# Convolution stage pipelined over image pairs, with two taps in one tile for 20 of 32 filter rows

### What is the reference?

```python
xn = group_norm(x)                        # groups of 4 channels, per image
P = patches3x3(xn)                        # (b, 128*9, 784), zero padding
out = -sum_k |Wc[f, k] - P[b, k, l]|      # "distance": L1, 128 filters, k = 1152
x1 = x + out
y = act_quant(bn(conv3x3(x1, wq1)))       # 7 of 9 taps kept
x2 = act_quant(bn(conv3x3(y, wq2)) + x1)  # written to DRAM
```

### What does the change do?

The distance of a pair is now a list of 268 steps in place of 288. For 20 of the 32 filter rows of each group, the tiles of taps 0 and 1 are one tile: ScalarE writes max(x0 - w0, 0) for tap 0, and VectorE adds max(x1, w1) for tap 1 to it in place, image by image; the constant w1 in the sum of the weights is corrected for that. The other tiles are dealt to VectorE and ScalarE step by step by a running sum of assumed costs. The steps of a pair are written out, and the loop over pairs holds two pairs.

Generators ("tracks") place other work between the steps: the norm of the next pair at steps 60 to 112, the box sums, now on VectorE, from step 130, and x1, convolutions, quantization and result of the last pair at steps 2 to 41. For this, x and its norm have two buffers, x1 has its own tile, and the convolutions write to three more PSUM banks. The zeroing matmuls are gone (the first step starts the sums), and -x + w is folded into the input ahead of time ("shift").

```diff
 
-VEC_SHARE = [3 if r % 2 == 0 else 2 for r in range(32)]
-VEC_TILES = sum(VEC_SHARE); ACT_TILES = 4 * 32 - VEC_TILES
+
+
+MERGED = 20; TAP_A, TAP_B = 0, 1
+FIRST_MERGED = 14
+COST = dict(vec=0.95, act=1.55, merge=1.85)
+
+
+def distance_steps():
+
+    steps = 9 * 32 - MERGED
+    groups = []
+    for g in range(4):
+        rows = range(MERGED)
+        at = {FIRST_MERGED + int((k + g / 4) * (steps - FIRST_MERGED - 6) / MERGED): r for k, r in enumerate(sorted(rows))}
+        assert len(at) == MERGED
+        plain = iter([(t, r) for t in range(TAPS) for r in range(32) if not (r in rows and t in (TAP_A, TAP_B))])
+        groups.append([("merged", TAP_A, at[s]) if s in at else ("plain",) + next(plain) for s in range(steps)])
+    out = []
+    vec = act = 0.0
+    for s in range(steps):
+        if s in EXTRA_VEC: vec += EXTRA_VEC[s]
+        step = [None] * 4
+        for g in range(4):
+            if groups[g][s][0] == "merged":
+                step[g] = groups[g][s] + ("act",); act += COST["act"]; vec += COST["merge"]
+        for g in range(4):
+            if step[g] is None:
+                e = "vec" if vec + COST["vec"] <= act + COST["act"] else "act"
+                if e == "vec": vec += COST["vec"]
+                else: act += COST["act"]
+                step[g] = groups[g][s] + (e,)
+        out.append(step)
+    return out
+
+
+
+AT_X1 = 2
+AT_C1 = [7, 11, 15, 19]
+AT_A1 = [c + 6 for c in AT_C1]
+AT_Q = [c + 8 for c in AT_C1]
+AT_C2 = [22, 24, 30, 32]
+AT_OUT = [c + 5 for c in AT_C2]
...
+
+AT_GN = dict(stats=60, aggr=65, mean=72, dev=78, devs=86, var=92, std=96, xn=104, shift=110)
+
+AT_BOX = [130, 134, 138, 142]; AT_BOX_SUM = 150
+EXTRA_VEC = {AT_X1: 2.6, **{s: 0.8 for s in AT_Q}, **{s + 2: 2.2 for s in AT_OUT}, 62: 2.5, 66: 0.5, 80: 0.6, 93: 0.5, 106: 1.4, 111: 1.1, **{s: 1.9 for s in AT_BOX}}
+DISTANCE = distance_steps()
+NSTEP = len(DISTANCE)
+VEC_UP = []; ACT_UP = []
+for _step in DISTANCE:
+    VEC_UP.append((VEC_UP[-1] if VEC_UP else 0) + sum(2 * (kind == "merged") + (e == "vec") for kind, _, _, e in _step))
+    ACT_UP.append((ACT_UP[-1] if ACT_UP else 0) + sum(e == "act" for _, _, _, e in _step))
 
...
+        def pairs(e, one_pair):
+
+            one_pair(0, 0, True, False)
+            with e.Fori(0, (NP - 2) // 2) as pp:
+                one_pair(2 * pp + 1, 1, False, False, pp)
+                one_pair(2 * pp + 2, 0, False, False, pp)
+            one_pair(NP - 1, 1, False, True)
+
+        def in_step(step, due, tracks):
+            for n, track in enumerate(tracks):
+                while due[n] is not None and due[n] <= step:
+                    due[n] = next(track, None)
+        def run(tracks, body):
+            due = [next(track, None) for track in tracks]
+            body(lambda step: in_step(step, due, tracks))
+            in_step(999, due, tracks)
...
+            def one_pair(p, buf, first, last, pp=None):
+                if not last:
+
+                    wait(sp, s_x1, 4 * p)
+                    wait(sp, s_x, 16 * p + 16)
+                    sp.dma_start(xin2[:, 1 - buf], ai["x"][bass.ds(p + 1, 1)].rearrange("a i c t -> c (a i) t")).then_inc(s_x, 16)
+                if not first: store(p - 1)
+            pairs(sp, one_pair)
+            store(NP - 1)
+
...
+            def tail(d):
+                for c in range(4):
+                    yield AT_C1[c]
+                    if c == 0:
+                        wait(pe, s_x1, 4 * d + 4)
+                        wait(pe, s_accr, 4 * d)
+                    if c == 3: wait(pe, s_a1, 4 * d + 1)
+                    conv(pst[:, c % 3, 0:HALF], wq1, x1p, c // 2, c % 2, s_c1)
+                for c in range(4):
+                    yield AT_C2[c]
+                    if c % 2 == 0: wait(pe, s_q, 4 * d + c + 2)
+                    if c < 3: wait(pe, s_a1, 4 * d + c + 2)
+                    else: wait(pe, s_accr, 4 * d + 1)
+                    conv(pst[:, (c + 1) % 3, 0:HALF], wq2b, xq, c // 2, c % 2, s_c2)
+            def box_sum(p):
+                yield AT_BOX_SUM
+                wait(pe, s_box, p + 1)
                 for ch in range(4):
-                    pe.matmul(acc[:, ch, 0:HALF], zero_bf[:, 0:128], zero_bf[:, 128:128 + HALF], start=True, stop=False, skip_group_check=True)
-                with pe.Fori(0, 3) as dy:
-                    with pe.Fori(0, 3) as dx:
-                        j = 9 * p + 3 * dy + dx
-                        vec = act = 0
-                        for r in range(32):
-                            vec += VEC_SHARE[r]; act += 4 - VEC_SHARE[r]
-
-                            pe.wait_ge(s_tv, j * VEC_TILES + vec)
-                            pe.wait_ge(s_ta, j * ACT_TILES + act)
-                            for ch in range(4):
-                                for g in range(4):
-                                    mm = pe.matmul(acc[32 * g:32 * g + 32, ch, 0:HALF], onehot[:, 31 - r:63 - r], ring[:, r % RING, g, ch * HALF:(ch + 1) * HALF],
-                                                   start=False, stop=False, skip_group_check=True)
-                            mm.then_inc(s_free, 1)
-
-                pe.wait_ge(s_box, p + 1)
-                bx = box[:, :, :, :].rearrange("c i h w -> c (i h w)")
-                for ch in range(4):
-                    mm = pe.matmul(acc[:, ch, 0:HALF], minus_half[:, :], bx[:, ch * HALF:(ch + 1) * HALF], start=False, stop=True, skip_group_check=True)
-                mm.then_inc(s_acc, 1)
-
-                pe.wait_ge(s_x1, p + 1)
-                for im in range(2):
-                    for h in range(2):
-                        for t in KEPT_TAPS:
-                            y, x = t // 3, t % 3
-                            mm = pe.matmul(acc[:, 2 * im + h, 0:HALF], wq1[:, t, :], xn[:, im, y + ROWS * h:y + ROWS * (h + 1), x:x + HW],
-                                           start=(t == KEPT_TAPS[0]), stop=(t == KEPT_TAPS[-1]))
-                        mm.then_inc(s_c1, 1)
-                for im in range(2):
-                    pe.wait_ge(s_q, 4 * p + 2 * im + 2)
-                    for h in range(2):
-                        for t in KEPT_TAPS:
-                            y, x = t // 3, t % 3
-                            mm = pe.matmul(acc[:, 2 * im + h, 0:HALF], wq2b[:, t, :], xq[:, im, y + ROWS * h:y + ROWS * (h + 1), x:x + HW],
-                                           start=(t == KEPT_TAPS[0]), stop=(t == KEPT_TAPS[-1]))
-                        mm.then_inc(s_c2, 1)
+                    pe.matmul(acc[:, ch, 0:HALF], minus_half[:, :], box[:, ch // 2, ROWS * (ch % 2):ROWS * (ch % 2 + 1), :].rearrange("c h w -> c (h w)"), start=False, stop=False, skip_group_check=True)
+            def one_pair(p, buf, first, last, pp=None):
+                tracks = [box_sum(p)]
+                if not first: tracks.append(tail(p - 1))
+                if not last: tracks.append(normalize(p + 1))
+                def body(done):
+                    for s, step in enumerate(DISTANCE):
+                        wait(pe, s_tv, VEC_UP[-1] * p + VEC_UP[s])
+                        wait(pe, s_ta, ACT_UP[-1] * p + ACT_UP[s])
+                        for ch in range(4):
+
+                            if s == 0 and not first: wait(pe, s_x1, 4 * (p - 1) + ch + 1)
+                            for g in range(4):
+                                r = step[g][2]
+                                mm = pe.matmul(acc[32 * g:32 * g + 32, ch, 0:HALF], onehot[:, 31 - r:63 - r], ring[:, s % RING, g, ch * HALF:(ch + 1) * HALF],
+                                               start=(s == 0), stop=(s == NSTEP - 1), skip_group_check=True)
+                            if s == NSTEP - 1 and ch < 3: mm.then_inc(s_acc, 1)
+                        mm.then_inc(s_free, 1)
+                        done(s)
+                run(tracks, body)
+            run([normalize(0)], lambda done: None)
+            pairs(pe, one_pair)
+            run([tail(NP - 1)], lambda done: None)
...
+            def tail(d):
                 for c in range(4):
-                    act.wait_ge(s_c1, 4 * p + c + 1)
-                    act.activation(act1[:, c, :], acc[:, c, 0:HALF], ACT.Relu, scale=bn_q[:, 0:1], bias=bn_shift[:, 0:1]).then_inc(s_a1, 1)
+                    yield AT_A1[c]
+                    wait(act, s_c1, 4 * d + c + 1)
+                    act.activation(act1[:, c, :], pst[:, c % 3, 0:HALF], ACT.Relu, scale=bn_q[:, 0:1], bias=bn_shift[:, 0:1]).then_inc(s_a1, 1)
+            def one_pair(p, buf, first, last, pp=None):
+                tracks = []
+                if not first: tracks.append(tail(p - 1))
+                if not last: tracks.append(normalize(p + 1))
+                xn = xn2[:, buf]
+                def body(done):
+                    wait(act, s_xn, 2 * p + 2)
+                    for s, step in enumerate(DISTANCE):
+                        mine = [g for g in range(4) if step[g][3] == "act"]
+                        mine.sort(key=lambda g: step[g][0] != "merged")
```

(160 more changed lines are left out.)

149 lines of the change are left out of this document (65 added, 84 removed).

### What did one profiled run look like?

The page is one execution under the profiler, slowest core; times in us unless marked ns, Lnnn a source line. Parts: engine busy times, 40 slices in busy tenths (PEclk is TensorE's granted clock), DMA queues, the critical chain, the costliest instruction groups (busy, mean ns, idle before and its releaser), DMA issues. The chain is left out here.

```text
span 13579.4 us, 320458 instructions
## 1 busy us (share of the span) xinstructions
PE 12646.4 (93%) x128658; PEld 6147.6 (45%) x128658; DVE 11715.2 (86%) x21048; ACT 11095.8 (82%) x7140; POOL 254.3 (2%) x125
## 2 busy tenths in 40 slices
PE   8999999999999999999867999999999999999999
PEld 3433433333333333333323455555555555555556
DVE  8888888888988888888799988998888998888981
ACT  7878778787887878878688888888888888888882
POOL 0000000000000000000000000000000000000000
PEclk9999999999999999999989999999999999999999
DMA  0000000000000000000010111111111111111113
GB/s 11 2 6 2 4 4 2 6 2 6 2 2 6 2 6 2 2 6 2 14 48 2 40 48 50 48 51 44 46 47 50 49 49 46 45 49 50 46 51 104
DMA packets 290098, 356.95 MB, mean 26 GB/s; under 512 B 28040, under 2 KB 242960, under 8 KB 288656
## 3 DMA queue, kind: packets, MB, share of 16 engines
q1 hardware_dynamic: 288656, 335.48, 8.4%
HBM read 314.14 MB, written 21.23 MB: 25 GB/s over the span
## 5 line engine op out<-in xcount | busy, mean ns | idle before, releaser
L139 PE MATMUL c_acc<-c_ring,c_onehot 128*32 128x392 f32 x73728 | 6128.9, 495 | 235.3 <-DVE c_ring L260 145.0
L260 DVE TENSOR_SCALAR c_ring<-c_xn,c_w 128x1568 f32 x5760 | 5642.3, 1048 | 648.9 <-PE c_acc L139 642.8
L186 ACT ACTIVATE c_ring<-c_xn,c_w_neg 128x1568 f32 x3456 | 5331.2, 1606 | 980.5 <-PE c_acc L139 962.6
L887 ACT ACTIVATE t_ring<-t_ring 128x3136 f32<-128x3136 f32 (+4 forms) x2160 | 5138.8, 2403 | 552.2 <-DVE t_ring L1189 536.5
L1189 DVE TENSOR_SCALAR t_ring<-t_proj 128x784 f32<-128x784 f32 (+4 forms) x10240 | 4276.1, 489 | 564.3 <-PE t_psS L798 551.0
L139 PEld LDWEIGHTS c_acc<-c_ring,c_onehot 128*32 128x32 f32 x73728 | 2472.5, 111 | 3891.7 <-issue 3746.9
L798 PE MATMUL t_psS<-t_ring,t_vhot 128*32 128x392 f32 (+3 forms) x36864 | 2834.0, 436 | 189.4 <-ACT t_ring L887 159.1
L755 PE MATMUL t_psC<-t_filter_work 128*128 128x392 f32 (+3 forms) x6144 | 1645.3, 402 | 47.5 <-ACT t_filter_work L874 47.5
L798 PEld LDWEIGHTS t_psS<-t_ring,t_vhot 128*32 128x32 f32 x36864 | 1027.1, 111 | 1248.5 <-issue 555.4
L755 PEld LDWEIGHTS t_psC<-t_filter_work 128*128 128x128 f32 x6144 | 1135.2, 192 | 710.3 <-ACT t_filter_work L874 65.6
L766 PE MATMUL t_psS<-t_filter_work 128*128 128x98 f32 (+2 forms) x4096 | 956.2, 356 | 0.0
(11 more groups left out here) (212 smaller groups left out, 3375.6 us busy)
## 6 DMA issues: line engine op xcount, KB each, us to landing
t_filter_work<-in_toep_dram SPq DMA_DIRECT2D x256, 393.0 KB, 3.3
t_filter_work<-mix_scratch SPq DMA_DIRECT2D x512, 192.0 KB, 2.4
t_filter_work<-in_toep_dram SPq DMA_DIRECT2D x256, 197.0 KB, 2.6
t_filter_work<-mix_scratch SPq DMA_DIRECT2D x512, 64.0 KB, 1.8
mix_scratch<-t_filter_work SPq DMA_DIRECT2D x4, 2048.0 KB, 9.5
c_xin<-in_x_dram SPq DMA_DIRECT2D x8, 784.0 KB, 4.3
x_scratch<-c_xout SPq DMA_DIRECT2D x8, 784.0 KB, 3.4
t_proj<-x_scratch SPq DMA_DIRECT2D x16, 392.0 KB, 3.2
```

Source lines behind the costliest of these rows:

```text
L139: mm = pe.matmul(acc[32 * g:32 * g + 32, ch, 0:HALF], onehot[:, 31 - r:63 - r], ring[:, r % RING, g, ch * HALF:(ch + 1) * HALF], start=Fal ...
L186: act.activation(ring[:, r % RING, g, :].rearrange("c (i h w) -> c i h w", i=2, h=HW), xn[:, :, bass.ds(dy, HW), bass.ds(dx, HW)], ACT.Rel ...
L260: dve.tensor_scalar(ring[:, r % RING, g, :].rearrange("c (i h w) -> c i h w", i=2, h=HW), xn[:, :, bass.ds(dy, HW), bass.ds(dx, HW)], w0[: ...
L887: act.activation(ring[:, st % RINGS, 0:n], ring[:, st % RINGS, 0:n], ACT.Tanh).then_inc(th.s, 1)
```

### What were the times without the change?

| what | value |
|---|---|
| median time of 3 | 13612.95 us (13599.4 to 13621.69) |
| profiled execution, time and span | 13581.18 us, 13579.4 us |
| TensorE (PE) busy | 12646.4 us, 93% |
| VectorE (DVE) busy | 11715.2 us, 86% |
| ScalarE (ACT) busy | 11095.8 us, 82% |
| GpSimd (POOL) busy | 254.3 us, 2% |
| mean granted TensorE clock | 0.977 |

### What was predicted before the run?

Three nearly equal engines (VectorE 753 us, ScalarE 742, TensorE 740) plus coupling loss bound a pair at 770 us; the stage, 46 + 8 x 770 + 40 = 6246 us, was 500 us less, giving 13,110 us, range 12,980 to 13,290.

### Faster or slower?

The kernel now needs 4.5% less time.

The kernel after takes 12988.99 us (median of 4, 12987.82 to 12991.36) against 13606.17 us before in the same comparison: 617 us less, ratio 0.9547, 95% interval 0.953 to 0.9563. The forecast of 13,110 us was 121 us too high, inside its range. The profiled executions are 593 us apart (spans of 13,579.4 and 12,986.1 us): the kernel before took from 13,568 to 13,622 us in all its executions, and its profile is one of the quicker ones, while the kernel after stays within 4 us.

What follows compares the result with a forecast made beforehand.

Steps and rivals of the forecast that it cites:

- TensorE set the pace and the producers take over: Convolution stage: TensorE paced the old taps; after, it needs 740 us a pair, VectorE 753 us and ScalarE 742 us.
- the 840 us of an old pair: Convolution stage before: seven pairs from first to last box matmuls take 840 us each, with everything serial between pairs.
- The price used for a step, 2.65 us: Steady part of a tap: TensorE's 32 matmuls of one step take 2.65 us, so 268 steps take 710 us.
- the producers' sum: Work of a new pair: VectorE 578 + 145 + 30 = 753 us with about 590 tiles, ScalarE 742 us with 480.
- VectorE's 0.98 us a tile: Plain tiles on VectorE: 0.98 us each, busy time over count, so 578 us for about 590 tiles.
- A merged pass, put at 0.9 us: Merged tiles on VectorE: two passes of 784 elements cost about 1.8 us, 145 us a pair for 80 tiles.
- the small work: Box sums (7 us), norm and result moved into the taps: about 30 us a pair more on VectorE.
- the loss by coupling: New pair: three engines within 2%, coupled by four ring slots and merged passes waiting for ScalarE, lose something more.
- 770 us for a pair: Convolution stage after: each of eight pairs takes 770 us, coupling loss included, in place of 840 us.
- the 40 us forecast: End of the convolution stage after: 40 us added for the last pair's tail.
- the starting point: Whole kernel: the time before, from which 500 us were taken as the stage falls from 6746 to 6246 us.
- The slower side: Merged passes each expose a ScalarE tile on VectorE: 123 us more, 893 us a pair, about 14,040 us; chance 0.04.

### Why was the prediction right in direction and short by a fifth?

**What the 617 us are.** A pair of images takes 763.6 us in place of 840.2, and no single cause makes up most of that. Four were measured, each by itself. With the merged tiles undone the kernel took 13,187 us, 198 us more than the change. With only the loops over taps written out, the kernel before gained 153 us (13,584 to 13,431 us). With convolutions and norm back between the pairs, the change lost 120 us (13,109 us). With the box sums back on GpSimd it lost 83 us (13,072 us). These add up to 554 us. The first matmul also comes 6 us earlier (46.4 to 40.0 us). Of the other 57 us, 24 are the spread of the kernel before, as the profiled executions differ by 593 us only; the last 33 weren't tried alone. The four effects act on one another, and three were measured by undoing and one by doing, so the sum closes only roughly.

**Right: TensorE set the pace and the producers take over.** The forecast said that TensorE paced the old taps and that the three engines would end within 2% of each other. In a pair after, VectorE is busy for 738 us, ScalarE for 726 us, and TensorE's own work, with 27 us of box and convolution matmuls, is 268 x 2.64 + 27 = 735 us (the trace has it busy for 747, small gaps included). Leaving one of two merged passes out made the new kernel 150 us faster, so VectorE's load now counts; before, VectorE waited 642.8 us for TensorE in the stage.

**Wrong step: the 840 us of an old pair were never broken up.** The forecast had 288 steps and a serial stretch between the pairs, which it did not add up. With 2.64 us a step and the 46 us of that stretch (without its last stop) it is 806 us, 34 us short of the 840 measured. Nearly all of that was two costs that the diff removes in passing: eight loop turns, 18.7 us by the pair's 821.5 us (from the box matmuls, 6558.0 - 807.4 over 7) once they are written out, and a 13.2 us stop at the pair's start, when GpSimd's box sums hold up VectorE's tiles. The price used for a step, 2.65 us, was right, so this gap spoiled the explanation more than the sum.

**Wrong step: the producers' sum.** It said 753 us for VectorE and 742 us for ScalarE in a pair; they were busy 738 and 726 us. The numbers of tiles were right (594 and 478, for 590 and 482), the prices were not. VectorE's 0.98 us a tile was a mean over the old stage, in which 30 tiles at a pair's start took 40.2 us beside GpSimd's box sums (874.97 to 915.16 us) and every fifth tile stood at its full length before a wait; from start to start a tile takes 0.95 us after, 562 us for 594 in place of 578. ScalarE's price fell likewise from 1.54 to 1.51 us. A merged pass, put at 0.9 us, takes 0.95 us, 151 us a pair in place of 145, and the small work some 25 us in place of 30. So VectorE's errors went both ways, 21 us too much and 6 too little.

The 0.9 us came from 2.9 us for 2880 elements, a mean that mixes two sizes. Apart, and with a shorter addition of the kernel before (count, busy us, mean ns):

```profile
L1193 DVE TENSOR_TENSOR t_ring<-t_proj 128x2880 f32<-128x2880 f32 x96 | 295.9, 3153 | 0.0
L1193 DVE TENSOR_TENSOR t_ring<-t_proj 128x1152 f32<-128x1152 f32 x16 | 21.6, 1351 | 0.0
...
L266 DVE TENSOR_TENSOR c_xn<-c_xin,c_tmp 128x784 f32<-128x784 f32 x16 | 15.6, 977 | 0.6
```

From 784 to 2880 elements that is 1.04 ns an element, and 0.16 us are left that do not shrink with the length; 2.9 us scaled by length alone would give 0.79 us. By the Trainium skill (VectorE: DVE Perf Modes, The TRN2 errata) an fp32 addition of two tensors takes (N + 151) / 0.96 ns, 974 ns for 784 elements as an estimate. The trace agrees for the addition, 977 ns; the merged pass, another operation with two inputs, lasts 1.03 us, as long as a whole plain tile of 1568 elements with its one input. So one pass over half a tile costs as much as a whole plain tile.

**Wrong step: the loss by coupling, 17 us above the slowest engine, put at 770 us for a pair.** The pair took 763.6 us, 25.6 us above VectorE's 738 us. The loss is real and larger than forecast, and the error hides behind the one before: 15 us too much for VectorE and 9 us too little for the loss. That 770 us came within 6 us of the pair is in good part luck. The loss does not come from three nearly equal engines meeting in a short ring: where they do so, VectorE loses 2 of 660 us. The load is uneven along the pair. In its first 95 us, where the convolutions stand, TensorE is busy 95 of 95 us and VectorE 71; in the other 660 us VectorE is busy for 658. With six of seven convolution taps left out the kernel became 130 us faster (16.4 of 20 us a pair), and with half the merged passes left out 150 us faster, all of it in the other part. Each part has its own limit, and four ring slots hold no more than 4 x 2.64 = 10.6 us of TensorE's work to carry from one into the other; a longer ring wasn't tried. It fits that pipelining brought 17.5 us a pair of the 42 us that it hides, and merging 25.7 of 53: without merged tiles TensorE, at 288 x 2.64 + 27 = 787 us, sets the pace of 789 us, and with them VectorE's 738 us and the uneven load do.

**Smaller terms.** 8 x (770 - 763.6) = 51 us of the 121 us come from the pair. The first pair has no convolutions to carry and took 744 us (40.0 to 783.9), 20 us less than the others; the front is 6 us and the last pair, without a norm, 3 us shorter; from the last step to the second stage are 33.5 us (6126.0 to 6159.5) in place of the 40 us forecast. Together these are 87 us. The other 34 us lie in the starting point: the forecast took the saving from one execution of the kernel before, with a span of 13,579.4 us, and subtracted it from the median of others, 13,612.95 us.

**The slower side** would have needed each merged pass to expose a ScalarE tile. VectorE waited 96.3 us for ScalarE before merged passes in the whole stage, 12 us a pair and not 123. That ScalarE was mostly ahead by some slots of the ring is how I read it; it was not tried. The price named for this side doesn't follow from the forecast's own sum either: 46 + 8 x 893 + 40 us for the stage gives about 14,100 us in all, not 14,040.

### What carries over to other kernels?

Before pricing a pipelined version, break the old period up until nothing of it is left; what remains unexplained (here 34 of 840 us: loop turns and a collision of GpSimd with VectorE) often goes with the same diff. Take the price of an operation from rows of its own size, not from a mean over several, and count from start to start where operations follow closely. Then price the new one part by part and not by busy shares of the whole: where extra work for one engine is put in a lump, that engine sets the pace there and the others idle, and a ring of four slots carries only four steps' worth of slack over. A merged tile saves TensorE a quarter of a step, but its two passes cost VectorE about as much as two plain tiles.

### What did the runs show of the hardware that was not expected?

- A turn of a loop that TensorE, VectorE and ScalarE share cost TensorE 1.8 to 2.6 us of standstill each time, though the ring lets the other two run up to four steps ahead; with loops and computed addresses written out, the stops between the taps are gone.
- While GpSimd ran additions of 4.1 us each, VectorE got one instruction through for each of them, whatever its kind: two-input passes took 3.38 and 4.24 us and one-input tiles 4.30 and 4.27 us, in place of 1.02 us.
- The first convolution took 21.57 us behind an idle stretch of 3.97 us, with a mean granted clock of 0.74 of full (between 1.2 and 2.4 GHz) from 832 to 845 us and 1.00 from 845 us on. It took 18.70 us in the kernel with the pipeline undone, where TensorE had idled for 0.69 us just before and the clock was 1.00, and 4 x 4.88 = 19.5 us when its pieces stood between steps at a granted clock of 1.00.
